# Edge attention in groups of four slots, graph attention on data kept in SBUF: a four-layer graph network on one core

### What is the reference?

```python
# transformer layer (layers 0, 2, 3 of the reference)
q, k, v = split(layer_norm(x, g1, be1) @ w_qkv)
scores = where(adj != 0, q @ k.T * HEAD_DIM ** -0.5, -inf)   # by head
x = x + softmax(scores) @ v @ w_proj + b_proj
x = x + gelu(layer_norm(x, g2, be2) @ w1 + b1) @ w2 + b2

# graph attention layer (layer 1 of the reference), 64 wide
h = x @ Wt.T + bt
s = leaky_relu(h @ Wa.T + ba, 0.2)
w = softmax(where(adj > 0, s, NEG), axis=1)   # s is of the row
y = x + (w @ h) @ Wp.T + bp
x = gamma * (y - mean(y)) * rsqrt(var(y) + eps) + beta
```

### Which lines change?

- The own slot and the neighbour slots of a tile form groups of up to four: 75 groups a layer in place of 147 duos. VectorE works on a group with one product, one sum by head, one weighing and one addition of its second half to its first. TensorE takes what is left, one or two slots.
- One SBUF area of 44 cells holds the edges; the same area holds the preparation's buffers, and the whole transposed adjacency during graph attention.
- x and h stay in SBUF in the order of places. h is moved out of PSUM by ScalarE in place of VectorE. The transposed adjacency is stored with one row per source node, in pieces of 512 bytes, and is gathered in the order of places by 26 indirect DMAs once the last edges of layer 0 are used.
- Graph attention multiplies all 26 target tiles first, stores the sums in HBM, gathers them by place, and then takes the pairs through normalisation and q, k, v. Scale and shift after the normalisation move from GpSimd to VectorE. The keys and values of the next layer are scattered by GpSimd, and its own rows are stored and loaded by plain DMAs.

```diff
-RING = 22
-AHEAD = 5
+CELLS = 44
+WIDE = 4
+LANDINGS = 22
+AHEAD = 3
...
     slots = [SLOTS[b] for b in block_at]
-    duos = [1 + -(-c // 2) for c in slots]
-    first_duo = [sum(duos[:t]) for t in range(T)]
-    N_DUOS = sum(duos)
+
+    groups = [-(-(c + 1) // WIDE) for c in slots]
+    first_group = [sum(groups[:t]) for t in range(T)]
+    N_GROUPS = sum(groups)
+
+    def width(t, j):
+        return min(WIDE, slots[t] + 1 - WIDE * j)
+
+
+    cell_of, freed_by, owner, cell = {}, {}, {}, 0
+    for t in range(T):
+        for j in range(groups[t]):
+            size = width(t, j) + (j == 0)
+            cell = 0 if cell + size > CELLS else cell
+            cell_of[t, j] = cell
+            freed_by[t, j] = max([owner.get(c, -1) for c in range(cell, cell + size)])
+            for c in range(cell, cell + size):
+                owner[c] = first_group[t] + j
+            cell += size
...
+        h_all = sbuf("h_by_place", [P, T, GH])
+        real = sbuf("is_a_node", [P, T])
+
+        big = sbuf("edges_or_adjacency", [P, CELLS * 2 * D])
+        ring = big[:].rearrange("p (r c) -> p r c", r=CELLS)
+        atb = big[:, 0:T * NP // 4].bitcast(F8).rearrange("p (t n) -> p t n", t=T)
...
+        def store_own(sync, phase, g):
+
+            for i in range(2):
+                t = 2 * g + i
+                sync.wait_ge(S["o0_free"], uses.no("o0", phase, f"qk{i}", g))
+                sync.wait_ge(S["o1_free"], uses.no("o1", phase, f"v{i}", g))
+                sync.dma_start(own_d[t * P:(t + 1) * P, :], kv_st[:, i, :]).then_inc(S[f"own_stored_{i}"], 16)
+
+        def scatter_kv(pool, phase, g, table):
+
+            for i in range(2):
+                t = 2 * g + i
+                pool.wait_ge(S["o0_free"], uses.no("o0", phase, f"qk{i}", g))
+                pool.wait_ge(S["o1_free"], uses.no("o1", phase, f"v{i}", g))
+                at = bass.IndirectOffsetOnAxis(ap=kv_row[table][:, t:t + 1], axis=0)
+                pool.indirect_dma_start(kv_d[table], at, kv_st[:, i, D:3 * D], None).then_inc(S[f"kv_scattered_{i}"], 16)
...
-            adj_i = sbuf("adj_by_target", [P, 3, NP], I32, ph)
-            at_st = sbuf("adj_transposed_tile", [P, 3, NP], F8, ph)
+            adj_i = big[:, 0:3 * NP].bitcast(I32).rearrange("p (b n) -> p b n", b=3)
+            at_f = big[:, 3 * NP:5 * NP].rearrange("p (b m n) -> p b m n", b=2, m=T)
+            at_st = big[:, 3 * NP:5 * NP].bitcast(F8).rearrange("p (b m n) -> p b m n", b=2, m=T)
...
-                    if t < T:
+                    if t < T and (t % 4 == 3 or t == T - 1):
                         sync.wait_ge(S["edges_f8"], t + 1)
-                        sync.dma_start(adjT_d[t], at_st[:, t % 3, :]).then_inc(S[f"adjT_moved_{t % 3}"], 16)
+                        c, n = t // 4 * P, (t % 4 + 1) * P // 4
+                        sync.dma_start(adjT_d[:, c:c + n].rearrange("(m p) n -> p m n", p=P),
+                                       at_f[:, t // 4 % 2, :, 0:n]).then_inc(S[f"adjT_moved_{t // 4 % 2}"], 16)
...
-                scores = [("scores", t, j) for j in range(duos[t])] if t < T else []
-                values = [("values", t - 1, j) for j in range(duos[t - 1])] if t > 0 else []
-                head, rest = scores[:3], scores[3:]
+                scores = [("scores", t, j) for j in range(groups[t])] if t < T else []
+                values = [("values", t - 1, j) for j in range(groups[t - 1])] if t > 0 else []
+                head, rest = scores[:2], scores[2:]
...
                     def gather_up(t, j):
-                        k = first_duo[t] + j
+                        k = first_group[t] + j
                         pe.wait_ge(S["spreadable"], U0 + k + 1)
                         if j == 0 and T0 + t >= 1:
                             pe.wait_ge(S["a_free"], T0 + t)
-                        pe.matmul(ps_a[:, 0:D], identf[:], ring[:, k % RING, 0, D:2 * D], start=(j == 0),
-                                  stop=(j == duos[t] - 1)).then_inc(S["spread"], 1)
+                        n = min(width(t, j), 2)
+                        for i in range(n):
+                            m = pe.matmul(ps_a[:, 0:D], identf[:], cells(t, j)[:, i, D:2 * D], start=(j == 0 and i == 0),
+                                          stop=(j == groups[t] - 1 and i == n - 1))
+                        m.then_inc(S["spread"], 1)
...
+                        elif stage[:8] == "gat_tile":
+                            act.wait_ge(S["o0_full"], uses.no("o0", phase, stage, g))
+                            act.activation(h_all[:, 2 * g + int(stage[8]), :], ps_o[:, 0, 0:GH], ACT.Copy).then_inc(S["o0_free"], 1)
...
                     def scores_of(t, j):
-                        k, n = first_duo[t] + j, width(t, j)
+                        k, n = first_group[t] + j, width(t, j)
                         landed(dve, t, j)
                         if U0 + k >= 2:
                             dve.wait_ge(S["score"], U0 + k - 1)
-                        q = own_duo(t)[:, 2 * D:3 * D].unsqueeze(1).to_broadcast([P, n, D])
-                        dve.tensor_tensor(prod[:, k % 2, 0:n, :], ring[:, k % RING, 0:n, 0:D], q, ALU.mult).then_inc(S["product"], 1)
-                        bg.advance()
+                        q = own_row(t)[:, D:2 * D].unsqueeze(1).to_broadcast([P, n, D])
+                        dve.tensor_tensor(prod[:, k % 2, 0:n, :], cells(t, j)[:, :, 0:D], q, ALU.mult).then_inc(S["product"], 1)
+                        bg.advance(2)
 
                     def sums_of(t, j):
-                        k, n = first_duo[t] + j, width(t, j)
+                        k, n = first_group[t] + j, width(t, j)
                         dve.wait_ge(S["product"], U0 + k + 1)
-                        dve.tensor_reduce(score[:, t % 2, first_slot(j) * HEADS:(first_slot(j) + n) * HEADS],
+                        dve.tensor_reduce(score[:, t % 2, WIDE * j * HEADS:(WIDE * j + n) * HEADS],
                                           prod[:, k % 2, 0:n, :].rearrange("p i (h c) -> p (i h) c", c=HD), AX_X, ALU.add).then_inc(S["score"], 1)
...
                     def values_of(t, j):
-                        k, n = first_duo[t] + j, width(t, j)
+                        k, n = first_group[t] + j, width(t, j)
                         if j == 0:
                             bg.complete(chain_of["softmax", t])
                             dve.wait_ge(S["weight"], T0 + t + 1)
-                        v = ring[:, k % RING, 0:n, D:2 * D].rearrange("p i (h c) -> p i h c", c=HD)
-                        w = ps_q[:, t % 2, first_slot(j) * HEADS:(first_slot(j) + n) * HEADS].rearrange("p (i h) -> p i h", h=HEADS)
+                        of = cells(t, j)[:, :, D:2 * D]
+                        v = of.rearrange("p i (h c) -> p i h c", c=HD)
+                        w = ps_q[:, t % 2, WIDE * j * HEADS:(WIDE * j + n) * HEADS].rearrange("p (i h) -> p i h", h=HEADS)
                         last = dve.tensor_tensor(v, v, w.unsqueeze(3).to_broadcast([P, n, HEADS, HD]), ALU.mult)
                         if j == 0:
                             chain_of["sum", t] = bg.start(denominator(t))
-                        if n == 2:
+                        if n > 2:
                             last.then_inc(vec.sem, vec.one())
                             m = vec.n
                             bg.advance()
                             dve.wait_ge(vec.sem, m)
-                            of = ring[:, k % RING, :, D:2 * D]
-                            last = dve.tensor_tensor(of[:, 0, :], of[:, 0, :], of[:, 1, :], ALU.add)
+                            last = dve.tensor_tensor(of[:, 0:n - 2, :], of[:, 0:n - 2, :], of[:, 2:n, :], ALU.add)
                         last.then_inc(S["spreadable"], 1)
...
-                        elif stage[:8] == "gat_tile":
-                            t = 2 * g + int(stage[8])
-                            dve.wait_ge(S["o0_full"], uses.no("o0", phase, stage, g))
-                            dve.wait_ge(S["w_gat"], 48)
-                            dve.tensor_tensor(xh_st[:, b, t % 2, D:], ps_o[:, 0, 0:GH], g_rows[:, 0:GH], ALU.add).then_inc(S["o0_free"], 1)
...
                     def gather(t, j):
-                        k = first_duo[t] + j
-                        if j == 0 and L == 2:
-                            return
                         ring_free(pool, t, j)
-                        if j == 0:
+                        if j == 0 and L == 0:
                             if t >= 4:
-                                pool.wait_ge(S["product"], U0 + first_duo[t - 4] + 1)
-                            pool.indirect_dma_start(own_duo(t), None, rows_d[table], bass.IndirectOffsetOnAxis(
+                                pool.wait_ge(S["product"], U0 + first_group[t - 4] + 1)
+                            pool.indirect_dma_start(own_row(t), None, rows_d, bass.IndirectOffsetOnAxis(
                                 ap=ids[:, t:t + 1], axis=0)).then_inc(S[f"own_landed_{t % 4}"], 16)
```

(143 more changed lines are left out.)

451 lines of the change are left out of this document (214 added, 237 removed).

### Where does the old version spend its time?

The page is one execution under the profiler, slowest core; times in us unless marked ns, Lnnn a source line. Parts: engine busy times, 40 slices in busy tenths (PEclk is TensorE's granted clock), DMA queues, the critical chain, the costliest instruction groups (busy, mean ns, idle before and its releaser), DMA issues. The chain is left out here.

```text
span 1974.4 us, 21690 instructions
## 1 busy us (share of the span) xinstructions
PE 1430.8 (72%) x6500; PEld 1061.6 (54%) x6500; DVE 1376.9 (70%) x3617; ACT 601.9 (30%) x1081; POOL 1003.6 (51%) x1167
## 2 busy tenths in 40 slices
PE   3877305987788873799458887889871689798866
PEld 2544102766576652677226665666650367576655
DVE  5988438887978740666398878877612988889860
ACT  3665100432242311233204333343320124143321
POOL 1000356777676601244476767676215555756661
PEclk9998755999898986899759998999995699898988
DMA  9998346666665504443576667666216555765530
GB/s 359 370 379 326 112 123 185 201 194 176 196 189 169 166 7 152 132 166 138 186 213 197 199 186 221 191 202 202 83 53 225 186 168 169 202 188 169 154 120 11
DMA packets 126559, 358.47 MB, mean 182 GB/s; under 512 B 29076, under 2 KB 46744, under 8 KB 123096
## 3 DMA queue, kind: packets, MB, share of 16 engines
q0 software_dynamic: 68336, 223.81, 37.9%
q1 hardware_dynamic: 52872, 129.48, 18.2%
q10 hardware_dynamic: 5216, 3.58, 0.6%
HBM read 293.40 MB, written 63.39 MB: 181 GB/s over the span
## 5 line engine op out<-in xcount | busy, mean ns | idle before, releaser
L1318 POOL DMA_INDIRECT gathered_edges<-node_rows,neighbour_rows x693 | 702.5, 1014 | 214.4 <-issue 197.6
L1034 PE MATMUL ps_a<-gathered_edges,identity_f 128*128 128x256 f32 x882 | 322.7, 481 | 342.2 <-DVE gathered_edges L1210 236.5
L1034 PEld LDWEIGHTS ps_a<-gathered_edges,identity_f 128*128 128x128 f32 x882 | 178.4, 228 | 439.5 <-DVE gathered_edges L1210 253.6
L1172 DVE TENSOR_TENSOR query_times_key<-gathered_edges 128x512 f32<-128x512 f32 (+1 forms) x441 | 270.3, 616 | 85.5 <-DMA gathered_edges<-node_rows,node_of_place 30.8
L1068 PE MATMUL ps_w<-ff_input_transposed,w_and_w 128*128 128x256 f32 x1248 | 308.2, 404 | 8.1 <-ACT ff_input_transposed L287 8.1
L1080 PE MATMUL ps_o<-w_and_w,ff_hidden 128*128 128x256 f32 x1248 | 291.6, 385 | 0.0
L1068 PEld LDWEIGHTS ps_w<-ff_input_transposed,w_and_w 128*128 128x128 f32 x1248 | 255.3, 207 | 50.9 <-ACT ff_input_transposed L287 11.7
L1178 DVE TENSOR_REDUCE edge_scores<-query_times_key 128x16 f32<-128x512 f32 (+1 forms) x441 | 268.3, 610 | 2.5
L1210 DVE TENSOR_TENSOR gathered_edges<-gathered_edges,ps_q 128x512 f32<-128x512 f32 (+1 forms) x441 | 267.3, 606 | 3.8 <-ACT ps_q L1110 2.9
L1080 PEld LDWEIGHTS ps_o<-w_and_w,ff_hidden 128*128 128x128 f32 x1248 | 236.3, 192 | 40.2 <-issue 9.0
L305 PE MATMUL ps_o<-w_qkv,qkv_input_transposed 128*128 128x512 f32 (+1 forms) x624 | 238.6, 516 | 22.5 <-issue 21.5
(11 more groups left out here) (169 smaller groups left out, 1767.6 us busy)
## 6 DMA issues: line engine op xcount, KB each, us to landing
adj_by_target<-adj_by_target_tile SPq DMA_DIRECT2D x26, 1664.0 KB, 13.4
node_rows<-kvq_to_store SPq DMA_DIRECT2D x52, 384.0 KB, 2.5
gathered_edges<-node_rows,neighbour_rows POOLq DMA_INDIRECT x693, 3.8
adj_transposed<-adj_transposed_tile SPq DMA_DIRECT2D x26, 416.0 KB, 12.9
adj_transposed_in<-adj_transposed SPq DMA_DIRECT2D x26, 416.0 KB, 3.2
own_rows_by_place<-kvq_to_store SPq DMA_DIRECT2D x26, 384.0 KB, 2.7
gathered_edges<-own_rows_by_place SPq DMA_DIRECT2D x26, 384.0 KB, 4.5
node_rows<-x_nodes SPq DMA_DIRECT2D x52, 128.0 KB, 2.7
```

The costliest lines, as they stand in the source:

```text
L1034: pe.matmul(ps_a[:, 0:D], identf[:], ring[:, k % RING, 0, D:2 * D], start=(j == 0), stop=(j == duos[t] - 1)).then_inc(S["spread"], 1)
L1172: dve.tensor_tensor(prod[:, k % 2, 0:n, :], ring[:, k % RING, 0:n, 0:D], q, ALU.mult).then_inc(S["product"], 1)
L1318: pool.indirect_dma_start(ring[:, k % RING, i, :], None, halves_d[table], bass.IndirectOffsetOnAxis(ap=nbr_row[:, t, c:c + 1], axis=0)).th ...
```

### What were the times without the change?

| | us |
|---|---|
| median of 3 executions | 1975.6 |
| lowest, highest | 1972.52, 1980.3 |
| the profiled execution, by its own time | 1976.18 |
| its span in the profile | 1974.4 |

### Faster or slower?

The kernel now needs 1.4% more time.

The changed kernel takes 2001.65 us (median of 4, 1998.93 to 2003.55) against 1974.06 us for the kernel before, measured beside it. The ratio is 1.0143, with a 95% interval of 1.0123 to 1.0163: slower by 1.4%, 28 us. The profiled execution took 2000.08 us, with a span of 1998.3 us.

The account below looks back on a forecast made before the run. The prediction took TensorE and VectorE to bound the transformer layers together, each waiting in turn for the other. Its terms, -36 -12 -30 +25 +10 = -43 us, gave 1933 us, with a range of 1875 to 1985 us.

Parts of the forecast that it names:

- Each instruction taken away gives about 95 ns back, 25 us of VectorE a layer.: Transformer layers: 216 fewer instructions at 0.095 us and about 50 fewer additions at about 0.1 save VectorE some 25 us a layer.
- I expect half of this to show: 12 us a layer, 36 us in all.: Transformer layers: TensorE keeps its work, so only half of VectorE's saving shows, 12 us a layer, 36 us in all.
- VectorE stops moving h in layer 0: 12 us.: Layer 0: VectorE stood idle 75.0 us for moving h; other waits take over most, so 12 us less.
- Graph attention opens 30 us sooner, and is 25 us longer behind that.: Graph attention: earlier adjacency gathers and no x, h loads, 30 us less; separate sums, HBM round trip and VectorE-bound pairs, 25 more.
- bound by VectorE: Graph attention: pairs after the sums are held by VectorE, which takes over the scaling; part of the 25 us more.
- Preparation is 10 us longer for the smaller pieces.: Preparation: its DMAs are busy 0.99 of the time and store the adjacency in smaller pieces, 10 us more.
- -12, -30, +25 and +10 us: Terms besides the layers' -36 us: h in layer 0, graph attention's opening, graph attention after it, preparation.
- The strongest rival: TensorE alone holds the layers, no gain there; graph attention costs 50 us more, preparation 20: about 1990 us; slower given 0.14.

### Why was the prediction wrong?

**The main cause.** The kernel became slower since the edge work goes through VectorE and TensorE in groups of four slots. With everything else of the change kept and only the duos put back (groups of two slots, with the order of steps and the distance of the gathers that go with them), the kernel took 1979.3 us, against 2001.7 us with groups of four: 22 us of the loss of 28. With one stage, the addition of the projection, placed later in the first and the last layer of both, they took 1940.1 and 1972.5 us: 32 us. So groups of four cost time with either place.

**How it costs.** Against the kernel with duos put back, VectorE's busy time fell from 1382.0 to 1314.7 us, and its idle time rose from 588.2 (1970.2 - 1382.0) to 683.6 us (1998.3 - 1314.7), by 95 us. (The trace with duos is of an execution 7 us faster than their median.) Two waits make up for that: the one for the projection from 131.8 to 198.4 us and the one for gathered edges from 93.4 to 125.8 us, 99 us together. On the other side TensorE waits for weighed values 402.5 us instead of 320.4. A reading that fits these waits, but that no run isolates: the two engines hand work to each other in a fixed order; a group is 3.6 us of VectorE work (three operations of about 1.2 us on 1024 columns) and an addition of 0.7 us, so each side has fewer steps to put between a request and its answer, and each answer comes with the last of four slots. With gathers further ahead the waits for gathers fell by 34 us and the kernel took 2006.0 us; but the normalisation then waited 22 us more for a result of GpSimd, so this does not show that those waits cost nothing.

**Which layer it costs in hangs on the place.** In one trace of each kernel, groups of four make the first layer 8.0 us longer than duos do, the middle one 5.1 and the last 14.8. With the addition placed later it is 25.4, 1.6 and 2.1 us. So in the last layer the early place was nearly the whole cost of the groups, as far as single traces tell. In the first layer the later place helped duos (18.5 us) and hardly the groups of four (1.1 us), whose normalisation then waited 20.2 us for GpSimd instead of 1.5.

**"Each instruction taken away gives about 95 ns back, 25 us of VectorE a layer."** Right, or nearly. 729 fewer instructions (3584 to 2855) took 67.3 us off the busy time, 92 ns each, 22 us a layer. A small part of it is work and not instructions: TensorE takes 426 products instead of 408 to add up the slots, and 18 additions of 256 columns less on VectorE are 5 us at most (an estimate, at the 294 ns that 256 columns of a product take); without them it is 85 ns each. The Trainium skill, in "Perfetto Trace Analysis", section "Optimizing Scalar/DVE Operations", says that every such operation has a fixed cost and that grouping "can improve throughput if the engine is saturated"; the trace agrees that there is such a cost.

**"I expect half of this to show: 12 us a layer, 36 us in all."** This is the step that failed. The prediction named the exchange between the two engines, each waiting in turn for the other, and then priced only the busy time that VectorE saves, at one half; what coarser steps do to the waits it put at nothing. They cost more than all that was saved: nothing showed of the 67 us, and 22 to 32 us were lost. In the steady stretch from 500 to 600 us VectorE was busy 85.1 us before and 79.7 after, TensorE 82.8 and 79.3: both had room, and both got more of it. The profile before showed where the waits stood: 100.6 us of VectorE's idle time before one instruction, the addition of the projection, and 320 us in which TensorE waited for values. Moving only that addition and the deviation behind it a tenth of a pair later (about 3 us) in the first and last layer, with no work taken away, gave the kernel before 18 us, ratio 0.9926. The same section of the Trainium skill has a rule for engines that are not saturated and cause bubbles on others: "breaking up instructions may allow work to be completed sooner". The runs agree in direction, with 22 and 32 us for duos, though the order of steps changed with them.

**"VectorE stops moving h in layer 0: 12 us."** Near, but not isolated. From the first gather to the last addition layer 0 takes 471.3 us with duos put back, and 481.0 us before: 9.7 us less, in which the own slot joined the duos as well. No run moves h alone. In the change the groups ate most of it (479.3 us).

**"Graph attention opens 30 us sooner, and is 25 us longer behind that."** The signs were right, the first term was too large, and one reason was wrong. From the last addition of layer 0 to the first product with the adjacency it takes 26.3 us (776.6 - 750.3) instead of 47.5 (801.1 - 753.6), 21 us less. From there to the first gather of the next layer it takes 196.7 us instead of 168.5, 28 us more. Together 7 us lost where 5 were to be won. The pairs behind the sums are not "bound by VectorE": from 900 to 950 us TensorE is busy 47.6 us of 50 and VectorE 39.7.

**"Preparation is 10 us longer for the smaller pieces."** Wrong, it is not longer: the first gather comes at 271.0 us, and came at 272.6 us. All that was forecast besides the groups (-12, -30, +25 and +10 us) came to -7 us; measured, with duos put back, it is +4 us (1979.3 against 1975.0 us beside it).

**The strongest rival** named a time near the measured one (1990 us), with TensorE alone as the bound of the layers and 70 us lost in graph attention and preparation. Its terms do not add up to that time: with the 12 us for h and the 30 us for the opening kept, they give 2004 us. That this is close to the 2001.7 us is luck, as its mechanism did not happen. TensorE's busy time fell too (1430.8 to 1406.0 us), preparation and graph attention together lost 5 us (-1.6 and +7) and not 40 (the 70 less the 30 of the opening), and shorter steps of VectorE work made the layers shorter with TensorE's work nearly the same (1421.9 us busy with duos).

**What stays open.** How the 22 to 32 us divide between the size of an instruction and what changed with it, the order of steps and the distance of the gathers. Two other orders for groups of four were tried: one group instead of two ahead of a layer's first values gave 1999.9 us, and the end of a tile one group sooner 2047.0 us. The latter brought the first addition 6 us sooner, but in layer 0 the thirteen additions then spanned 404.0 us instead of 386.2, with VectorE's wait for TensorE's sums up from 37.3 to 147.2 us. That the right order would make groups of four as fast as duos is not excluded.

### What carries over to other kernels?

Fewer and larger instructions shorten an engine's busy time, here by 67 us. Where two engines, each busy about 80%, wait for each other in a fixed order, that need not be worth any time, and the longer steps can cost more than they save, here 22 to 32 us. In such a kernel look at the waits first: VectorE's largest one before the change was 100.6 us in 30 waits, 3.4 us each, ahead of one addition. Its place a tenth of a pair later (about 3 us) gave 18 us to the kernel before and 39 us to the change with duos, for one number in a schedule. Then see that what hangs on the moved stage, on a third engine too, still comes in time: with groups of four and the addition moved in all layers, the normalisation of the middle layer waited 65.5 us for GpSimd's result instead of 11.7.

### What did the runs show of the hardware?

- Storing the transposed adjacency in pieces of 512 bytes instead of 3328 did not make the preparation longer: the first gather came at 271.0 us instead of 272.6. The DMAs were a little busier for it, at 1.01 and 0.99 of the first and second 100 us instead of 0.99 and 0.92. No run changed the pieces alone.
- 26 indirect gathers of the adjacency (about 11 MB) fit into a stretch in which the DMAs had been idle: from 700 to 750 us they moved 188 GB/s instead of 13, and TensorE was no less busy there (43.1 us instead of 40.1).
